# Unused identity products on TensorE in the two softmax-attention loops of a small vision tower

## The edit

In both softmax attentions, TensorE gets further products of the 128x128 identity with itself (float32). They write 128 columns of PSUM bank 0 behind the scores, which nothing reads. Sixteen stand ahead of the score products of step 5 (the sixth), sixteen ahead of step 18, and two ahead of the score products of each of the steps 6 to 31. TensorE's hardware loop is split in two at step 18 for this; the streams of the other engines stay as they are.

```diff
         T, Q, V = banks[:, 0:2], banks[:, 2:6], banks[:, 6:8]
+        spare = banks[:, 0, 4 * SEQ:4 * SEQ + P]
...
+            def keep_warm(count):
+
+                for _ in range(count):
+                    nc.tensor.matmul(spare, c.ident[:, :], c.ident[:, :], start=True, stop=True)
+
             def step(t, p):
                 if at_work(t, 0):
                     pe.wait_ge(s_lq[p], (t - p) * 8 + 16)
                     if inner(t) or t >= 1:
                         pe.wait_ge(s_sub, t)
+                    if inner(t) or t >= 5:
+                        keep_warm(16 if not inner(t) and t == 5 else 2)
                     for cc in range(2):
...
-            steps(pe, step)
+            for t in range(6):
+                step(t, t % 2)
+            for first, end in ((3, 9), (9, TILES // 2)):
+                with pe.Fori(first, end) as i:
+                    for p in range(2):
+                        step(i * 2 + p, p)
+                if end < TILES // 2:
+                    pe.wait_ge(s_sub, end * 2)
+                    keep_warm(16)
+            for t in range(TILES, LAST):
+                step(t, t % 2)
```

## The computation

```python
scores = jnp.einsum('bqhd,bkhd->bhqk', q, k) / jnp.sqrt(jnp.float32(Dh))
attn = jax.nn.softmax(scores, axis=-1)
ao = jnp.einsum('bhqk,bkhd->bqhd', attn, v).reshape(B, S, D)
ao = ao @ out_proj_w.T + out_proj_b
x = x + ao
```

## Baseline

| | |
|---|---|
| time, median of 3 runs | 3200.22 us (3196.66 to 3241.92) |
| profiled execution, its own time | 3203.73 us |
| span of the profiled execution | 3202.0 us |
| mean granted TensorE clock over the span | 0.772 |
| TensorE busy over the span | 2570.9 us (80%) |
| VectorE busy | 1671.5 us (52%) |
| ScalarE busy | 986.0 us (31%) |
| first to last score product of the two loops | 759.7 to 944.8 us, 2784.7 to 2969.9 us |

### Profiler output for the unedited kernel

The page is one execution under the profiler, slowest core; times in us unless marked ns, Lnnn a source line. Parts: engine busy times, 40 slices in busy tenths (PEclk is TensorE's granted clock), DMA queues, the critical chain, the costliest instruction groups (busy, mean ns, idle before and its releaser), DMA issues. The chain is left out here.

```text
span 3202.0 us, 44625 instructions
## 1 busy us (share of the span) xinstructions
PE 2570.9 (80%) x16322; PEld 1785.4 (56%) x16322; DVE 1671.5 (52%) x2338; ACT 986.0 (31%) x1447; POOL 610.0 (19%) x344
## 2 busy tenths in 40 slices
PE   3989999778995079999037888898876699899799
PEld 2668888645775069899013333343333465577466
DVE  6237677343436111111237999999998445444311
ACT  3214344133321022222015455554442111133111
POOL 0000000000000610000614555555555000000000
PEclk8878688786555589999568888899988667555699
DMA  6001112133212155554202222222222111122000
GB/s 222 0 12 36 33 35 41 43 94 115 64 49 96 66 165 175 168 171 148 71 10 76 88 85 87 85 92 87 86 86 76 35 46 55 53 66 64 9 15 20
DMA packets 218396, 242.31 MB, mean 76 GB/s; under 512 B 64226, under 2 KB 160994, under 8 KB 216291
## 3 DMA queue, kind: packets, MB, share of 16 engines
q1 hardware_dynamic: 212164, 228.59, 23.8%
q0 software_dynamic: 6144, 12.59, 1.3%
HBM read 177.49 MB, written 54.00 MB: 72 GB/s over the span
## 5 line engine op out<-in xcount | busy, mean ns | idle before, releaser
L1653 POOL TENSOR_TENSOR s_hs<-s_hs,s_Cs 128x1536 f32<-128x1536 f32 x128 | 439.6, 3435 | 406.4 <-DVE s_banks L1713 406.4
L1923 PE MATMUL s_banks<-s_hs,ident 128*128 128x512 f32 x768 | 406.1, 672 | 87.8 <-POOL s_hs L1653 68.0
L1719 DVE TENSOR_TENSOR_SCAN s_hs<-s_dA,s_banks 128x1536 f32<-128x1536 f32 x128 | 429.3, 3354 | 28.5 <-ACT s_dA L1826 13.8
L1923 PEld LDWEIGHTS s_banks<-s_hs,ident 128*128 128x128 f32 x768 | 157.7, 214 | 317.9 <-issue 205.6
L858 POOL TENSOR_TENSOR h<-h,x 128x192 f32<-128x192 f32 x64 | 37.7, 589 | 1448.5 <-DVE x L977 946.2
L1494 PE MATMUL e_H<-e_sT,e_w 96*128 96x256 f32 x936 | 236.3, 381 | 6.1 <-DMA e_b<-in_eb 6.1
L1437 ACT ACTIVATE e_hT<-e_H,e_w 128x256 f32<-128x256 f32 x234 | 110.8, 474 | 383.0 <-PE e_H L1494 383.0
L1386 DVE TENSOR_SCALAR e_sT<-e_T,cols 96x256 f32<-96x256 f32 x78 | 38.7, 535 | 325.2 <-PE e_T L1473 325.2
L1487 PE MATMUL e_O<-e_w,e_hT 128*128 128x192 f32 x936 | 192.1, 331 | 0.0
L1494 PEld LDWEIGHTS e_H<-e_sT,e_w 96*128 96x128 f32 x936 | 173.2, 191 | 21.7 <-DMA e_b<-in_eb 6.6
L1487 PEld LDWEIGHTS e_O<-e_w,e_hT 128*128 128x128 f32 x936 | 157.7, 190 | 18.4 <-ACT e_hT L1437 8.1
(11 more groups left out here) (353 smaller groups left out, 4478.1 us busy)
## 6 DMA issues: line engine op xcount, KB each, us to landing
s_Bs<-scan_rows SPq DMA_DIRECT2D x128, 256.0 KB, 3.5
s_Cs<-scan_rows SPq DMA_DIRECT2D x128, 256.0 KB, 3.2
e_w<-in_e SPq DMA_DIRECT2D x39, 579.0 KB, 5.3
e_w<-in_e SPq DMA_DIRECT2D x39, 576.0 KB, 4.9
xin<-in_patches SPq DMA_DIRECT2D x8, 1536.0 KB, 8.5
query_key_rows<-a_qkT SPq DMA_DIRECT2D x8, 1152.0 KB, 7.0
a_qk<-query_key_rows SPq DMA_DIRECT2D x32, 288.0 KB, 3.3
query_key_rows<-m_qkT SPq DMA_DIRECT2D x8, 1152.0 KB, 6.2
```

The costliest lines, as they stand in the source:

```text
L1653: nc.gpsimd.tensor_tensor(by_chunk(hs[:, r]), by_chunk(hs[:, r]), Cs[:, k].broadcast_to([P, IC, GT]), ALU.mult).then_inc(s_hc, 1)
L1719: nc.vector.tensor_tensor_scan(hs[:, s % HR], dA[:, p], U, 0.0, ALU.mult, ALU.add).then_inc(s_scan, 1)
L1923: mm = nc.tensor.matmul(Y[:, i, :], c.ident[:, :], hs[:, s % HR, i * GT:(i + 1) * GT], start=(s == 0), stop=(s % STATES == STATES - 1))
```

## Forecast, written ahead of the run

TensorE's low clock was taken to bound the two softmax loops: 108 us saved by faster steps, less 21 us for the sixteens and about one step in ten still slow, leaves some 80 us: 3120 us, range 3080 to 3200.

## Timing with the edit

The kernel now needs 3.7% less time.

| | before | after |
|---|---|---|
| time, median | 3201.76 us (3196.66 to 3241.92, 4 runs) | 3093.15 us (3074.47 to 3105.19, 4 runs) |
| ratio to before, 95% interval | | 0.9628 [0.9579, 0.9678] |
| profiled execution: span | 3202.0 us | 3072.8 us |
| mean granted clock over the span | 0.772 | 0.825 |
| first loop, first score product to last transpose of the output | 759.7 to 963.8: 204.1 us | 746.1 to 894.7: 148.6 us |

The kernel got 3.7% faster. The two loops are 55.5 and 54.8 us shorter, 110.3 us together, and the medians differ by 108.6 us: all of the gain is made in the loops. In the pair of traces the spans differ by more, 129.2 us, mostly as the second trace also reaches the first loop 13.6 us sooner.

The account below looks back on a forecast made before the run.

Parts of the forecast that it names:

- That TensorE's clock, not its work, bounds the loops: Both softmax loops, 201 us each: TensorE, busy 48 of 50 us at clock 0.50, paces the steps; the prize is the clock.
- A TensorE without gaps and a later start of the scores: Rivals set up for the experiments, softmax loops: fuller TensorE whatever it computes, or later scores, makes the gain; no chance given.
- The forecast's way to a slower kernel: Softmax loops: clock stays 0.50, extra products cost 32 us and sixteens 28 us, 3260 us; slower by over 2%, chance 0.13.
- Nor did the clock swing: Softmax loops: clock swings as in linear attention, high in about 60% of steps, some 3155 us; within 2%, chance 0.29.
- The step at full clock: Each softmax step falls from 6.20 us to near 4.1 us, saving 2.0 us in 27 steps of two loops, 108 us.
- the one that the clock does not touch: In each softmax step, ScalarE's two evictions with their handovers, about 1.2 us, stay the same at full clock.
- the value products: 48 small products in a softmax step, perhaps issue-bound, were to shrink from 1.4 to 1.0 us.
- the rest of a step: The other 3.6 us of a softmax step were to halve to 1.8 us at full clock.
- The step before: A softmax step before the change takes 6.20 us, from one group of score products to the next.
- Which products do the lifting: Softmax loops: sixteen dense identity products should lift the clock, costing 21 us in all; two per step probably hold it.
- That the steps between would lose the clock without the twos: Softmax steps: the lifted clock needs two products per step to hold; sixteens alone were forecast at 3140 to 3200 us.
- one step in ten: Softmax loops: about one step in ten still runs slow, leaving some 80 us of saving.

## Afterwards

### Why the prediction was right, and where its picture was not

**The cause.** The kernel gets faster because TensorE's granted clock in the two softmax loops goes from 0.50 to 1.00 (from 1.2 to 2.4 GHz), and a step with it from 6.27 to 4.07 us (means of two steps). The two loops shrink from 204.1 and 204.3 us to 148.6 and 149.5 us, 110.3 us in all, against 108.6 us between the medians (3201.76 and 3093.15 us). What raises the clock is full-array products directly behind the transposes and ahead of the scores. Four kernels had them, with sixteen, two or one as the first dose, and in all eight of their loops the clock rose within 0.6 to 2.2 us of the first such product. Four had none, or had narrow or moved ones, and in none of their eight loops did it rise: as many products on 32 rows and 64 columns of the array left it at 0.50 (3249.97 us), and so did two full ones a step moved behind the scores (3246.94 us). The mean granted clock over the whole span agrees, in every execution for which it was taken: 0.804 to 0.827 with the first four kernels, 0.763 to 0.778 with the others.

**That TensorE's clock, not its work, bounds the loops** was right. TensorE was busy 96% of the time before at 0.50. The Trainium skill, in TensorE: Matmul & The Clock Gate, Part 1 (What's actually happening), says that "the default state is throttled, and activity releases the throttle". The traces agree in part: full products lifted the clock here, but the engine's busy share does not tell whether it rises, as 50.00 of 50 us busy with narrow products left it at 0.50.

**The alternative explanations.** TensorE's loop was also split in two; with the split alone the kernel took 3201.5 us, ratio 0.9998 [0.9968, 1.0027]. So the split gave nothing. A TensorE without gaps and a later start of the scores fall with the narrow products, which had both and took 3249.97 us. The forecast's way to a slower kernel was a clock that stays at 0.50, at 3260 us. It did not come about, and the two variants in which the clock did stay there took 3249.97 and 3246.94 us. Nor did the clock swing, as it would have for some 3155 us: it was 1.00 from the first group to the last steps of both loops.

**The step at full clock** was sized well as a sum: 4.1 us forecast, 4.07 measured. Of its parts, the one that the clock does not touch (ScalarE's two evictions between the last transpose and the projection) was right, 1.2 us assumed and 1.24 measured. Two others missed and cancelled, which is luck: the value products shrank from 1.42 to 0.82 us and not to 1.0, and the rest of a step, projection and transposes, fell from 3.54 to 1.94 us and not to 1.8. The step before was put at 6.20 us from a single one, the shorter of two lengths that take turns; the mean is 6.27, so a step saves 2.20 us and not 2.0. The two products were said to hide mostly under the evictions; they hide wholly: steps at full clock take 4.06 us without them and 4.07 with them, and TensorE's wait ahead of the projection goes from 0.63 to 0.19 us.

**Which products do the lifting** was wrong. The prediction had the sixteen dense ones lift the clock and the two in a step merely hold it. With the two in a step alone the kernel took 3077.24 us, ratio 0.9588 [0.9544, 0.9633], and the first pair lifted the clock within about 2 us; a single product a step gave 3069.97 us, 0.9617 [0.9572, 0.9662]. Next to the twos, the sixteens are only a cost. They were priced at 21 us; in the traces the loops are 12.7 us longer with them (148.6 and 149.5 against 141.9 and 143.5 us). Part of the difference is that the clock rises in the middle of the first group, which took 4.7 us (767.51 to 772.24) where 7 were assumed, and that ScalarE's evictions run under each group.

**That the steps between would lose the clock without the twos** was half right. With the sixteens alone the kernel took 3111.28 us (0.9687 [0.9617, 0.9757]). In one loop the plain steps held 1.00 over all twelve steps between the groups and for some 47 us behind the second; in the other they lost it about 11 us behind the first group and held it from the second to the end of the loop. The same code thus has both clocks in it, and one run tells little of which it gets.

**The size.** 3120 us was forecast and 3093.15 measured, inside the range of 3080 to 3200 us. The saving was 109 us instead of 80. The terms that were off: one step in ten was assumed to stay slow, and none did behind the first group (about 10 us); the sixteens cost 8 us less; a step saved 0.2 us more (about 10 us); and the last steps of the pipeline, behind the last scores, were put at nothing, though they got 6.1 and 4.5 us shorter, in part at the high clock too. In the two traces of before and after the parts add up: 108.1 us are saved between the scores of step 5 and those of step 31 (the second sixteen counted in), 10.6 us in the last steps, and 8.4 us are lost where the first sixteen stand, 110.3 us in all.

**What stays open.** The same products lift the clock in one place and not in the other, and one in the right place is enough; what it is in the place that counts is not shown. The length of an unbroken stretch on the array does not explain it by itself. Eight transposes with one product behind them, 2.33 us in all, lifted the clock; eight transposes alone, 1.90 us, did not; but the two moved products ran without a break into the projection, on at least 96 rows and all 128 columns, for 2.43 us, and did not lift it either. The stretch account fits only if the projection counts for less than the identity's products and the transposes. No run lengthened a stretch by other means or broke up the transposes at the high clock, and the moved products also wrote to another PSUM bank, which was not tried by itself. Nor does any run show why the plain steps keep the high clock in one loop and lose it in another: TensorE's wait ahead of the projection was 0.79 us just before each of the two falls, and 0.87 us in a step that kept the clock.

### What to carry to other kernels

Read the granted clock of each loop beside TensorE's busy share: the loops here were 96% busy at 0.50 and had three tenths of their time to give (204 to about 142 us, with two products a step and no group). Then try one unused full-array product in each gap of the step, first where full-array work already stands and where it fills a wait of the high-clock schedule: there it cost nothing, while two products in the next gap cost 1.6% and lifted nothing. This is one pair of loops on one core; the right gap elsewhere has to be found by trying. Try the smallest dose first and judge by the clock in the trace, in more than one loop, as a mixture near the edge can hold either clock.

### What the runs showed of the hardware that I had not expected

- A single float32 product of 128x128 with 128x128 in each step, in the right place, moved the clock from 0.50 to 1.00 within about 2 us and held it to the last steps. Sixteen of them did not do more.
- The clock does not follow TensorE's busy time: 100% busy with products on 32 rows and 64 columns added stayed at 0.50, and 94% busy with full ones had 1.00. Two full products a step had no effect between the scores and the projection, and one was enough ahead of the scores.
- There is a hysteresis of a kind: the plain step never rose from 0.50 in the two loops of the kernel before and of the one with the split alone, but once lifted it ran at 1.00 for 47 us and more in three of four stretches, and for about 11 us in the fourth.
